# A weight copy on GpSimd in place of a DMA per tile, and another order of VectorE's work in the experts' stage

## The diff under test

All eight experts' weights are loaded into SBUF once (`w_resident`, one DMA of 8 x 132 KB) when the shared experts' last product is done. The first 15 tiles still get their weights by a DMA each; for the other 24 GpSimd copies them from `w_resident` into the ring, at an address from a register. SyncE's other loads move: the gather's index loads, the raw weights and the slots go into turns 0, 1, 3 and 4, and `weight_sums` on VectorE from turn 5 to 6. In the first two groups of the experts' stage the scatter tables come at experts 2, 4 and 7, `combine` after the evacuations of experts 5 and 6, and the tables of the choice after the first evacuation of the next group.

```diff
+            w_resident = over(at_wres, "w_resident", 0, E * W_SPARSE).rearrange("p (e k) -> p e k", e=E)
+            FIRST_TILES = RING * TRIO
+            def later_experts():
+                pool.wait_ge(s_sided, EXPERTS_READY)
+                for k in range(FIRST_TILES, SPARSE_TILES):
+                    copied_experts.append(pool.value_load(tile_expert[0:1, k:k + 1], min_val=0, max_val=E - 1))
+            def copy_weights():
+                pool.wait_ge(s_wcat, 48)
+                for k in range(FIRST_TILES, SPARSE_TILES):
+                    m = k // TRIO
+                    if k % TRIO == 0:
+                        pool.wait_ge(s_sd, m - RING + 1)
+                    w = w_resident[:, ds(copied_experts[k - FIRST_TILES], 1), :].rearrange("p o k -> p (o k)")
+                    pool.tensor_copy(w_ring[k % FIRST_TILES], w).then_inc(s_trio[m % RING], 1)
             def load_weights(m):
-                if m >= RING:
-                    sp.wait_ge(s_sd, m - RING + 1)
                 for k in range(TRIO * m, TRIO * (m + 1)):
-                    sp.dma_start(w_ring[k % (RING * TRIO)], wcat[ds(tile_experts[k], 1), :, :].rearrange("o p k -> (o p) k")
+                    sp.dma_start(w_ring[k], wcat[ds(tile_experts[k], 1), :, :].rearrange("o p k -> (o p) k")
                                  ).then_inc(s_trio[m % RING], 16)
...
                 for m in range(RING):
                     load_xs(m)
+                choice_store(0)
+                sp.wait_ge(s_down, ALL_UNITS)
+                sp.dma_start(w_resident, wcat.rearrange("e p k -> p e k")).then_inc(s_wcat, 16)
                 sp.wait_ge(s_vc, 32)
-                for k in range(2):
-                    gather_loads(0, k)
-                load_slots(0)
-                load_raw_weights()
                 for m in range(TRIOS):
                     if m + RING < TRIOS:
                         load_xs(m + RING)
-                        load_weights(m + RING)
+                    if m < 2:
+                        gather_loads(0, m)
+                    if m == 3:
+                        load_raw_weights()
+                    if m == 4:
+                        load_slots(0)
                     store_y(m)
...
-                    if m == 5:
+                    if m == 6:
                         weight_sums()
...
             def gather_pool():
+                later_experts()
+                copy_weights()
                 y_stored(pool, TRIOS - 1)
...
@@ group_pe @@
-                    if g in (1, 2) and u == 0:
+                    if g in (1, 2) and u == 4:
                         pe.wait_ge(s_dc, g * TABLES + TURNED)
+                    if g in (1, 2) and u == 2:
+                        pe.wait_ge(s_ye, g * E + 1)
+                        choice_transpose(g, y_bank[0][:, SIDE])
...
-                    if g < 2 and u == U2 - 1:
-                        pe.wait_ge(s_ye, g * E + E - 1)
-                        choice_transpose(g + 1, y_bank[0][:, SIDE])
@@ group_dve @@
-                    if g < 2 and e in (4, 6):
-                        combine(DENSE + 2 * g + e // 2 - 2)
-                    if g < 2 and e == 6:
-                        choice_scores(g + 1)
-                    if g < 2 and e == 7:
-                        choice_probs(g + 1)
...
-                    if g == 2:
+                    if g < 2:
+                        if e in (2, 4):
+                            scatter_tables(g, range(8) if e == 2 else range(8, 12))
+                    elif g == 2:
                         if e == 7:
                             scatter_tables(g, range(8, 16))
...
                     output_copy(g, e)
...
-                if g < 2:
-                    choice_tables(g + 1, y_bank[0][:, SIDE])
-                    choice_rows(g + 1)
+                    if g < 2:
+                        if e in (5, 6):
+                            combine(DENSE + 2 * g + e - 5)
+                        if e == 6:
+                            choice_scores(g + 1)
+                        if e == 7:
+                            scatter_tables(g, range(12, 16))
+                            choice_probs(g + 1)
+                    if 1 <= g < 3 and e == 0:
+                        choice_tables(g, y_bank[0][:, SIDE])
+                        choice_rows(g)
```

More of the change, by code:

```diff
@@ L341, in build_program @@
             x_rows = in_x1("x_rows", 2048, HALF * C)
+            at_wres = nc.sbuf_base
             hidden_hl = [[sbb(f"hidden{u}_{k}", [P, CHUNK], F32R) for k in ("high", "low")] for u in range(3)]
@@ L847, in scatter_pool @@
                                                 x_rows[:, i * C:(i + 1) * C], None).then_inc(s_scat, 16)
-            tile_experts = []
+            w_resident = over(at_wres, "w_resident", 0, E * W_SPARSE).rearrange("p (e k) -> p e k", e=E)
+            FIRST_TILES = RING * TRIO
+            tile_experts, copied_experts = [], []
+            def later_experts():
[10 more added lines that the diff above has]
+                    pool.tensor_copy(w_ring[k % FIRST_TILES], w).then_inc(s_trio[m % RING], 1)
             def load_weights(m):
-                if m >= RING:
-                    sp.wait_ge(s_sd, m - RING + 1)
                 for k in range(TRIO * m, TRIO * (m + 1)):
-                    sp.dma_start(w_ring[k % (RING * TRIO)], wcat[ds(tile_experts[k], 1), :, :].rearrange("o p k -> (o p) k")
+                    sp.dma_start(w_ring[k], wcat[ds(tile_experts[k], 1), :, :].rearrange("o p k -> (o p) k")
                                  ).then_inc(s_trio[m % RING], 16)
@@ L864, in load_xs @@
                 sp.dma_start(xs[m % RING].rearrange("p (j c) -> p j c", j=TRIO), rows).then_inc(s_trio[m % RING], 16)
-            TRIO_LOADED = 16 * (TRIO + 1)
+            TRIO_LOADED, TRIO_COPIED = 16 * (TRIO + 1), 16 + TRIO
             def store_y(m):
@@ L886, in shared_sp @@
                 sp.wait_ge(s_sided, EXPERTS_READY)
-                for k in range(SPARSE_TILES):
+                for k in range(FIRST_TILES):
                     tile_experts.append(sp.value_load(tile_expert[0:1, k:k + 1], min_val=0, max_val=E - 1))
@@ L890, in shared_sp @@
                     load_weights(m)
-                choice_store(0)
             def sparse_sp():
@@ L905, in sparse_sp @@
                         load_xs(m + RING)
-                        load_weights(m + RING)
+                    if m < 2:
[4 more added lines that the diff above has]
+                        load_slots(0)
                     store_y(m)
             def sparse_turn(m):
-                pe.wait_ge(s_trio[m % RING], TRIO_LOADED * (m // RING + 1))
+                pe.wait_ge(s_trio[m % RING], TRIO_LOADED + TRIO_COPIED * (m // RING))
                 if m < 2:
@@ L923, in sparse_up @@
                 for j in range(TRIO):
-                    w = w_ring[(TRIO * m + j) % (RING * TRIO)]
+                    w = w_ring[(TRIO * m + j) % FIRST_TILES]
                     mm = pe.matmul(bank[4 + m % 2][:, j * P:(j + 1) * P], w[:, 0:P], x_cols[m % 2][:, j * P:(j + 1) * P],
@@ L1954, in group_dve @@
                             gather_onehot(g + 1, (e - 2) // 2 if g == 0 else e - 3)
-                    if g == 2:
+                    if g < 2:
+                        if e in (2, 4):
+                            scatter_tables(g, range(8) if e == 2 else range(8, 12))
+                    elif g == 2:
                         if e == 7:
                             scatter_tables(g, range(8, 16))
[L1958 to L1961, removed]
+                    elif 2 <= e < 6:
+                        scatter_tables(g, range(4 * (e - 2), 4 * (e - 1)))
                     if k + 3 < GROUPS * E and not (g and e == 1):
```

## The computation

```python
# cond: two shared experts for every token, and 8 routed ones of which each token picks 2
for e in range(2):
    h = silu(x @ s_w1[e].T) * (x @ s_w3[e].T)
    shared_out += h @ s_w2[e].T
...
for e in range(8):
    h = gelu(x @ r_w1[e].T)
    routed_out += h @ r_w2[e].T * gates_full[:, e:e+1]      # two of the 8 gates of a token are not 0
out = (shared_out/2 + routed_out) / 4
# ffn: each expert takes its cap (top_k) best tokens of a sequence tile
probs = softmax(out @ gate_w)
top_p, top_idx = top_k(probs.transpose(0, 2, 1), cap)
y = gelu(take(out, top_idx) @ w1) @ w2 * top_p
x = x + zeros.at[top_idx].add(y)
# then an LSTM with a ternary ffn, an RNN with an ffn, a leaky RNN with a gated ffn, each added to x
```

## The kernel as it stood

| what | value |
|---|---|
| time, median of 3 (lowest, highest) | 560.34 us (558.55, 560.71) |
| profiled execution: its own time, its span | 560.55 us, 559.2 us |
| PE, DVE, ACT, POOL busy over the span | 94%, 78%, 64%, 33% |
| sparse phase, 148 to 184 us: PE busy, sum of nine windows of 4 us | 27.09 of 36 us |
| experts' stage, 200 to 224 us (end of its first group): PE busy, DVE busy | 20.74, 22.14 of 24 us |
| experts' stage, 240 to 264 us (end of its second group): PE busy, DVE busy | 20.45, 22.21 of 24 us |
| one trio's matmuls in the chain of waits: turn, up, down | 0.56, 0.67, 0.71 us |
| a trio's part of a gather product in that chain | 0.71 us |
| last `y_out` evacuation of the sparse phase ends | 184.3 us |

### Its profile

One profiled execution on the slowest core, in us unless ns is written; L12 is line 12 of the kernel. 1 busy time (PEld: TensorE's weight loads), 2 busy tenths in 40 slices (PEclk: granted clock), 3 DMA queues, 4 the chain that ended last, 5 costly groups with the idle time before them and its releaser, 6 DMA issues.

```text
span 559.2 us, 10400 instructions
## 1 busy us (share of the span) xinstructions
PE 526.6 (94%) x3320; PEld 452.9 (81%) x3320; DVE 435.0 (78%) x1135; ACT 358.9 (64%) x814; POOL 181.8 (33%) x188
## 2 busy tenths in 40 slices
PE   8999999999976998989999989899999999999997
PEld 7877886777766887978989977788999999997785
DVE  4987668467654589797876458998999999999966
ACT  4567753474534556355443346898888888888965
POOL 4688785773000577890730000001100000000100
PEclk9999999999999999989999999999999999999999
DMA  8635943343898422301200000113111111112111
GB/s 283 190 151 222 358 155 103 76 182 81 253 307 242 137 50 57 102 0 39 98 1 1 1 1 0 21 26 33 21 21 19 21 30 29 30 30 56 39 57 39
DMA packets 50405, 49.83 MB, mean 89 GB/s; under 512 B 23264, under 2 KB 42752, under 8 KB 49792
## 3 DMA queue, kind: packets, MB, share of 16 engines
q1 hardware_dynamic: 48304, 44.84, 26.9%
q0 software_dynamic: 2048, 4.33, 2.6%
HBM read 37.87 MB, written 10.69 MB: 87 GB/s over the span
## 4 chain that ended last, share of the span: by engine, by line
PE 63%; DVE 15%; SPq 8%; issue 5%; POOL 3%; DMA 3%; ACT 3%; DVEq 0%; ACTq 0%
PE bank L1718 6%; PE bank L370 5%; PE bank L372 5%; PE bank L371 5%; PE bank L2157 4%; PE bank L2243 4%; PE bank L2147 4%; SPq L888 3%; PE bank L2184 3%; PE bank L2185 3%; POOL y_rows L1025 3%; SPq L856 2%; DMA w_ring<-routed_w 2%; PE bank L1788 2%; DVE scat L1843 2%
## 5 line engine op out<-in xcount | busy, mean ns | idle before, releaser
L2538 POOL CAST h_high<-h 128x256 fp32r<-128x256 f32 x15 | 6.4, 425 | 197.7 <-ACT h L2349 191.3
L1025 POOL DMA_INDIRECT y_rows<-routed_y,slot_at x32 | 32.5, 1017 | 64.0 <-DMA routed_y<-y_out 54.6
L370 PE MATMUL bank<-xin_high,sw_high 128*128 128x256 f32 x128 | 43.8, 343 | 4.0 <-DVE sw_low L1691 3.5
L2184 PE MATMUL bank<-taps_high,q1T 128*128 128x512 f32 x94 | 43.1, 459 | 1.0 <-ACT q1T L2312 0.6
L846 POOL DMA_INDIRECT routed_x<-x_rows,slot_at x32 | 31.9, 996 | 17.2 <-issue 11.5
L2185 PE MATMUL bank<-taps_low,q1T 128*128 128x512 f32 x94 | 37.1, 394 | 0.0
L2147 PE MATMUL bank<-x,lstm_wx 128*128 128x128 f32 x256 | 34.4, 277 | 1.7 <-ACT gates_t L2285 0.9
L371 PE MATMUL bank<-xin_low,sw_high 128*128 128x256 f32 x128 | 36.0, 281 | 0.0
L2285 ACT ACTIVATE gates_t<-bank,lstm_b_half 128x128 f32<-128x128 f32 x96 | 28.3, 365 | 12.1 <-PE bank L2157 8.7
L372 PE MATMUL bank<-xin_high,sw_low 128*128 128x256 f32 x128 | 35.9, 281 | 0.0
L2147 PEld LDWEIGHTS bank<-x,lstm_wx 128*128 128x128 f32 x256 | 32.0, 191 | 4.5 <-ACT gates_t L2285 3.3
(11 more groups left out here) (325 smaller groups left out, 1757.2 us busy)
## 6 DMA issues: line engine op xcount, KB each, us to landing
big<-gates_scratch SPq DMA_DIRECT2D x3, 2048.0 KB, 7.5
w_ring<-routed_w SPq DMA_DIRECT2D x39, 132.0 KB, 3.1
w<-in_f_w SPq DMA_DIRECT2D x16, 256.0 KB, 4.5
onehot<-topi_scratch SPq DMA_DIRECT2D x8, 512.0 KB, 4.8
routed_y<-y_out SPq DMA_DIRECT2D x13, 204.0 KB, 3.6
xs<-routed_x SPq DMA_DIRECT2D x13, 192.0 KB, 3.6
outT<-x SPq DMA_DIRECT2D x15, 128.0 KB, 2.0
xT<-in_xT SPq DMA_DIRECT2D x3, 512.0 KB, 7.4
```

The costliest lines, as they stand in the source:

```text
L370: pe.matmul(dst, wh[:, cols], vh[:, :], start=start, stop=False)
L1025: pool.indirect_dma_start(y_rows[c % 2][:, r, i, :], None, ys_dram[:, :], bass.IndirectOffsetOnAxis(slot_at[:, r, tile:tile + 1], 0)).then ...
L2184: pe.matmul(dst, q, taps_high[:, 2 - j, :], start=True, stop=False)
```

## Forecast, written ahead of the run

The prediction took the weights' DMA to bound the sparse phase and VectorE the second half of groups 0 and 1 in the experts' stage. It summed 560.3 - 5 - 4 = 551.3 us and predicted 551.5 us, range 547 to 557.5.

## On the chip

The edit hardly moved the run time (-0.34%).

| | median | ratio to before, 95% interval |
|---|---|---|
| before | 560.94 us (20 runs) | |
| the change | 558.84 us (20 runs) | 0.9966 [0.9953, 0.9978] |

The change made the kernel 0.34% faster, 2.1 us between the medians, where 9 us were forecast. The profiled execution took 558.29 us with a span of 557.0 us. The rows show that this is the sum of a gain and a loss.

A forecast was written before the change was run, and what follows sets the result against it.

The forecast's parts named there:

- Sparse phase: Sparse phase: weight DMA bounds it; taking 24 loads off the queues gains 5 us, which passes to the end.
- copies on GpSimd would run ahead: Sparse phase: three copies make 1.5 to 1.8 us, under a trio's 1.94 us of matmuls, so they precede TensorE.
- the 8.9 us of TensorE's idle time there: Sparse phase: PE was busy 27.1 of 36 us, so 8.9 us were the most to be had.
- Experts' stage: Groups 0 and 1, second half: VectorE bounds; the new order gains 2 us a group with the clock, 4 in all.
- The clock: Experts' stage: a gain from the granted clock, counted within the 2 us taken for each group.
- the stretch at 0.88: Experts' stage: the second gap, of PE's idle 3.3 and 3.6 us, takes the granted clock down to 0.88.
- the forecast's own doubt, two combines in a row: Experts' stage: combining twice in a row after experts 5 and 6 still holds up some splits; no size given.
- The strongest way to the other side, slow copies on GpSimd: Sparse phase: copies over 1.2 us each, a trio 3.6 us, phase grows 7 us, 563 us; chance of slower 0.07.

## Looking back

### Why the prediction was wrong

The main cause of the measured outcome: the sparse phase's gain of 7.0 us was real (with it alone the kernel took 554.05 us), and the new order of VectorE's work lost 4.1 us of it (alone it took 565.16 us against 561.06), as ScalarE's list was left as it was. With ScalarE's exponential moved behind the second gelu of the next group, and nothing else, the changed kernel took 551.3 us.

**Sparse phase: 5 us forecast, 7.0 us measured. The direction was right and the size too small.** The forecast said that the loads of 132 KB a tile hold TensorE up, that copies on GpSimd would run ahead, and that the gain would pass to the end. This is what the rows show: TensorE's wait of 6.6 us for the weights' ring (`w_ring`) is gone, the copies take 407 ns where 0.5 to 0.6 us were estimated, no wait of TensorE is put down to them, and the first evacuation of the experts' stage starts at 182.5 us in place of 189.7. The forecast took 5 of the 8.9 us of TensorE's idle time there. It missed that SyncE also loses 24 register reads: its first weight load starts at 121.1 us in place of 135.3. With the reads alone taken out (each later tile with a fixed expert's weights) the kernel went from 561.06 to 558.78 us, so they are worth about 2.3 us. The other 4.7 us came with the rest of the sparse part, where the 24 loads go and SyncE's other loads move to later turns; which of the two gives how much stays open.

**Experts' stage: 4 us of gain forecast, and 4.1 us lost. This is the step that failed:** "The new order moves about 2.2 us of scatter tables to VectorE's idle time early in the group and 2.4 us of choice tables behind the next evacuation ... I take 2 us for each group with the clock". It weighed VectorE's list against TensorE's and left ScalarE's out. The waits that it wanted to remove did go: no wait for split weights (`sw_low`, 3.5 us before) or for the transposed probabilities of the choice (`probT`, 2.1 us) is left in the experts' stage. But ScalarE takes the exponential of the next choice at the end of each of the first two groups, ahead of the group's last copies and the next group's first gelu. The new order makes VectorE's scores come later against it: from the group's last gelu to the exponential it was 3.67 us and became 7.63 us. ScalarE's wait for the scores went from 2.5 us in two times to 12.0 us in two times. TensorE then waits 8.5 us in two stalls for the next group's first gelus (`th`), where in the old order it idled 6.8 us, spread over the second halves of two groups. Over the whole stage its idle time went from 7.7 to 10.6 us. The same two stalls of 8.5 us in all stand in the kernel with the new order alone, and none is left with the exponential moved.

With the old order the same place in ScalarE's list did little harm. Two kernels with the same sparse phase show why, the one with the sparse part alone and the changed one; they differ in the order of the experts' stage only, and ScalarE's list is the same. These are the group's last gelu and the exponential with the sparse part alone; in the changed kernel they start at 201.67 and 209.30 us:

```profile
203.28 0.62 ACT L1940 ACTIVATE pb<-bank 128x512 f32<-128x512 f32 x1
...
207.03 0.26 ACT L1548 ACTIVATE sel<-score 128x64 f32<-128x64 f32 x1 [1.84 <-DVE score L1543]
```

The new order brings the group's last gelu 1.6 us earlier and the exponential 2.3 us later. By VectorE's list, the splits no longer stand behind the combines, so TensorE gets ahead, and the scores now stand behind two combines in a row. In the old order both were late together, and ScalarE waited 1.84 us; in the new one it waits 5.72 us. The Trainium skill says under "PSUM — Partial Sum Buffer", section "Engine vs sequencer instructions", that the queues of ScalarE, VectorE and GpSimd are strictly first in, first out. The trace agrees: ScalarE stands idle for 5.72 us, until 209.30 us, although the matmuls that its next gelus read have all started by 208.25 us, and it does the exponential first.

**The clock: taken as a small bonus, it became a part of the loss.** The forecast wanted to win back the stretch at 0.88. In the changed kernel the clock averages 0.83 and 0.68 in the windows with the stalls, and the four matmuls right behind the second one take 2.07 us where four of the kind take 1.13 us behind a short wait in the kernel before. With the exponential moved all windows of the stage are at 1.00. TensorE's idle time over the stage is then 4.1 us shorter than in the changed kernel, and its 826 matmuls take 4.4 us less of busy time.

**The order is good once ScalarE's list follows it.** The changed kernel with the exponential moved takes 551.3 us and the sparse part with the old order 554.05 us. That is 2.7 us for the new order together with the moved exponential, where 4 were forecast; what the move would do in the old order was not run. The trace points to the forecast's own doubt, two combines in a row, for what is missing: the last evacuation of a group is still late, and TensorE waits 1.45 and 3.38 us for it. The 551.3 us stand close to the 551.5 us that were forecast, but for another kernel, and by a larger gain in the sparse phase and a smaller one in the order.

**The strongest way to the other side, slow copies on GpSimd (over 1.2 us each), did not come:** the median copy takes 0.41 us and the longest 0.92 us.

### What to carry to other kernels

When the work of one engine is put in another order, look at what each other engine's list has standing next to the moved results, not only at the engine that seemed to wait: a consumer in a first-in, first-out list holds up all that stands behind it. A small idle time ahead of an instruction ("1.75 <-DVE score") can mark such a place even where it costs nothing yet, since here it was small only as long as something else was late too. For loads at run-time addresses, weights that are loaded once and an on-chip copy for each use take the repeated loads off the queue, and move the register reads from the issuing engine to the copying one, which had time for them here.

### What the runs showed of the hardware

- A register read of a tile's expert on SyncE takes 0.55 to 0.59 us, worked out from the start of the first weight load: 135.26 us in the kernel before, 121.96 us where only 24 of the reads were taken out, and 121.11 us in the changed kernel.
- A GpSimd copy of 128x264 float32 at a register's address takes 407 ns, beside 425 ns for a cast of 128x256 at a fixed one: no extra for the address is visible.
- Each change of ScalarE's function between gelu and exponential shows as a table load of 1.28 us. The Trainium skill, "ScalarE: Activation LUTs", section "What ACT_TABLE_LOAD costs", states 1283 ns for the load, which the trace matches, and about 2.66 us with a drain. By the timeline the next gelu starts 0.02 us after the load ends (210.53 + 1.28 = 211.81, gelu at 211.83), and the load starts 0.01 us after the gelu ahead of it ends (201.67 + 0.62 = 202.29, load at 202.30). So no drain is seen around the load here, and the measurement decides.
